# A DLRM tower on one core: one-hot instructions over 3 rows of 171 row numbers, and low parts in pieces of 256 columns

## What was changed

The row numbers of a pair of tables are laid out by the host as 3 rows of 172, of which 171 are read; a one-hot instruction reads 3 x 171 of them and writes 513 columns instead of 512 (the last column is not used by the matmuls, which read columns 0 to 511). All five pairs are done so. A low part is subtracted in pieces of 256 columns instead of in one instruction of 512 to 1280. In each part but the first two, two of the four terms of the second layer's second half stand ahead of the last turned group instead of one; in the last part ScalarE empties the second layer's bank after the dot products instead of between them.

```diff
+ROW3 = 171
+IDS = 3 * (ROW3 + 1)
+SPLIT_PAIRS = (0, 1, 2, 3, 4)
...
-        ids_cast = sb("ids_cast", [128, (NH + NB) * HALF], i32)
+        ids_cast = sb("ids_cast", [128, (NH + NB) // 2, IDS], i32)
...
-        onehot = sb("onehot", [128, RING, 2, HALF], f32r)
+        onehot = sb("onehot", [128, RING, 2 * HALF + 2], f32r)
...
-                                                  onehot[0:HOT_K, (at + c) % RING, u, :],
+                                                  onehot[0:HOT_K, (at + c) % RING, u * HALF:(u + 1) * HALF],
...
-                    turn_and_layer2(k, 0, p, 1)
+                    turn_and_layer2(k, 0, p, 2)
...
-                    dots_out(k, 1, {1: lambda: layer2_out(q)})
+                    dots_out(k, 1)
+                    layer2_out(q)
...
             def split(j):
                 data = staged(dve, j)
                 dve.wait_ge(split_hi, j + 1)
-                rest(jobs[j][4], data, jobs[j][3]).then_inc(split_lo, 1)
+                for at in range(0, jobs[j][2], 256):
+                    part = slice(at, min(at + 256, jobs[j][2]))
+                    out = rest(jobs[j][4][:, part], data[:, part], jobs[j][3][:, part])
+                out.then_inc(split_lo, 1)
...
-                    ids = ids_cast[0:HOT_K, 2 * j * HALF:(2 * j + 2) * HALF].rearrange("p (u n) -> p u n", u=2)
-                    nc.vector.tensor_scalar(onehot[0:HOT_K, chunk % RING, :, :], ids, row_id[0:HOT_K, row:row + 1],
-                                            None, ALU.is_equal).then_inc(onehot_ready, 1)
+                    if j in SPLIT_PAIRS:
+                        ids = ids_cast[0:HOT_K, j, :].rearrange("p (a b) -> p a b", a=3)[:, :, 0:ROW3]
+                    else:
+                        ids = ids_cast[0:HOT_K, j, 0:2 * HALF]
+                    out = onehot[0:HOT_K, chunk % RING, 0:2 * HALF + (j in SPLIT_PAIRS)]
+                    nc.vector.tensor_scalar(out, ids, row_id[0:HOT_K, row:row + 1], None, ALU.is_equal)\
+                      .then_inc(onehot_ready, 1)
```

More of the change, by code:

```diff
@@ L290, in load_ids @@
             def load_ids(half, first, last):
-                src = ids_hot[bass.ds(half, 1), first * HALF:last * HALF]
-                return sp.dma_start(ids_cast[:, first * HALF:last * HALF],
-                                    bass.AP(src.tensor, src.offset, [[0, 128], [1, (last - first) * HALF]]))
+                a, b = first // 2, last // 2
+                src = ids_hot[bass.ds(half, 1), a * IDS:b * IDS]
+                return sp.dma_start(ids_cast[:, a:b, :], bass.AP(src.tensor, src.offset, [[0, 128], [1, (b - a) * IDS]]))
             def load_cast(part, half):
@@ L1073 @@
     ids_tiles = ids.transpose(1, 4, 0, 2, 3, 5).reshape(TILE, 2 * NHALF, TABLES)
-    ids_hot = ids[..., LOOK].transpose(0, 2, 5, 3, 4, 1).reshape(NHALF, (NH + NB) * HALF)
+    ids_hot = ids[..., LOOK].transpose(0, 2, 5, 3, 4, 1).reshape(NHALF, (NH + NB) // 2, 2 * HALF)
+    ids_hot = _np.pad(ids_hot, ((0, 0), (0, 0), (0, IDS - 2 * HALF)))
+    for j in SPLIT_PAIRS:
+        ids_hot[:, j] = _np.pad(ids_hot[:, j, 0:3 * ROW3].reshape(NHALF, 3, ROW3), ((0, 0), (0, 0), (0, 1))).reshape(NHALF, IDS)
+    ids_hot = ids_hot.reshape(NHALF, -1)
     dense = a["r_dense_features"].reshape(NHALF // 2, SPG, 2, GPH, D).transpose(0, 2, 4, 1, 3).reshape(NHALF, D, HALF)
```

## What the kernel has to compute

```python
e = jnp.stack([tbl_t[ids[:, t]] for t in range(26)], axis=1)      # (2048, 26, 128)
sd = jnp.einsum('bfd,bd->bf', e, r_dense_features)
ss = jnp.einsum('bfd,bgd->bfg', e, e)
iu, ju = jnp.triu_indices(26, k=1)
z = jnp.concatenate([r_dense_features, sd, ss[:, iu, ju]], axis=1)
h = jnp.concatenate([z, r_dense_features], axis=1)                # (2048, 607)
h = jnp.maximum(h @ W_top1 + b_top1, 0.0)                         # 512
h = jnp.maximum(h @ W_top2 + b_top2, 0.0)                         # 256
y = h @ W_top3
```

## Where the time went without the edit

| | |
|---|---|
| median of 3 runs (lowest to highest) | 393.63 us (387.7 to 395.8) |
| profiled execution: time, span | 390.62 us, 388.8 us |
| busy share of the span: PE, DVE, ACT, POOL | 88%, 65%, 47%, 71% |
| chain that ended last | POOL 62%, issue 19%, PE 15%, ACT 2% |
| gathers (L418) | x260, 276.7 us busy, mean 1064 ns; 80.7 us idle before them, 79.0 of it issue |
| one-hot instructions (L884) | x326, 148.2 us busy, mean 511 ns |
| 186 to 229 us: busy PE, DVE, ACT, POOL | 41.97, 30.55, 21.10, 33.03 us of 43 |
| 12 to 60 us: busy PE, DVE, ACT, POOL; clock | 30.47, 28.34, 21.20, 38.55 us of 48; 0.82 |

### Its profile

The page is one execution under the profiler, slowest core; times in us unless marked ns, Lnnn a source line. Parts: engine busy times, 40 slices in busy tenths (PEclk is TensorE's granted clock), DMA queues, the critical chain, the costliest instruction groups (busy, mean ns, idle before and its releaser), DMA issues.

```text
span 388.8 us, 10410 instructions
## 1 busy us (share of the span) xinstructions
PE 343.2 (88%) x4277; PEld 332.8 (86%) x4277; DVE 254.7 (65%) x598; ACT 180.8 (47%) x383; POOL 277.5 (71%) x268
## 2 busy tenths in 40 slices
PE   0559627997799999999999999999999999999987
PEld 0559616996699998999899989999899989999887
DVE  5477545994379753994399565985299457944353
ACT  2434733426352464428363465337352646246453
POOL 6888877877777777777777777877777777777000
PEclk9988875999999999999999999999999999999999
DMA  7997642834234523643253423552253434452000
GB/s 183 248 240 185 217 124 55 209 83 158 82 91 125 163 56 83 141 141 96 80 124 95 160 58 97 134 167 56 83 134 97 147 83 97 118 166 52 20 3 1
DMA packets 39227, 45.21 MB, mean 116 GB/s; under 512 B 26348, under 2 KB 30597, under 8 KB 38157
## 3 DMA queue, kind: packets, MB, share of 16 engines
q1 hardware_dynamic: 30861, 27.50, 26.0%
q0 software_dynamic: 8320, 17.06, 16.4%
HBM read 39.68 MB, written 4.85 MB: 115 GB/s over the span
## 4 chain that ended last, share of the span: by engine, by line
POOL 62%; issue 19%; PE 15%; ACT 2%; DMA 1%; DVE 0%; POOLq 0%
POOL emb L418 62%; PE misc_ps L533 4%; PE hot_ps L448 3%; PE dots_ps L448 2%; PE dots_ps L489 1%; PE hot_ps L489 1%; PE hot_ps L533 1%; PE turn_ps L533 1%; PE misc_ps L588 1%; PE turn_ps L467 1%; ACT dots L717 1%; DMA emb<-tbl,index 1%; DMA index<-ids_tiles 0%; ACT embT L717 0%; PE dots_ps L533 0%
## 5 line engine op out<-in xcount | busy, mean ns | idle before, releaser
L418 POOL DMA_INDIRECT emb<-tbl,index x260 | 276.7, 1064 | 80.7 <-issue 79.0
L884 DVE TENSOR_SCALAR onehot<-ids_cast,row_id 125x512 fp32r<-125x512 int32 x326 | 148.2, 511 | 3.9 <-DMA ids_cast<-ids_hot 3.5
L448 PE MATMUL hot_ps<-onehot,hot_hi 125*128 125x256 f32 x256 | 66.1, 296 | 16.8 <-DVE hot_lo L857 12.7
L448 PEld LDWEIGHTS hot_ps<-onehot,hot_hi 125*128 125x128 f32 x256 | 51.5, 201 | 17.3 <-issue 12.6
L448 PE MATMUL hot_ps<-onehot,hot_lo 125*128 125x256 f32 x256 | 64.9, 291 | 0.0
L448 PE MATMUL dots_ps<-onehot,hot_hi 125*128 125x256 f32 x256 | 62.3, 284 | 1.6 <-DVE onehot L884 1.6
L448 PE MATMUL dots_ps<-onehot,hot_lo 125*128 125x256 f32 x256 | 62.1, 283 | 0.0
L467 PE MATMUL turn_ps<-ident,emb 128*128 128x128 f32 x260 | 39.9, 284 | 18.7 <-DMA emb<-tbl,index 14.8
L717 ACT ACTIVATE embT<-turn_ps 128x512 f32<-128x512 f32 (+1 forms) x64 | 38.9, 643 | 36.3 <-PE turn_ps L467 36.2
L853 DVE COPY dots<-hot_ps 32x208 f32<-32x208 f32 x60 | 21.9, 365 | 46.5 <-PE hot_ps L489 45.1
L717 ACT ACTIVATE embT<-hot_ps 128x256 f32<-128x256 f32 x46 | 26.1, 678 | 55.9 <-PE hot_ps L448 55.9
(11 more groups left out here) (129 smaller groups left out, 554.9 us busy)
## 6 DMA issues: line engine op xcount, KB each, us to landing
ids_cast<-ids_hot SPq DMA_DIRECT2D x8, 1024.0 KB, 4.9
spill<-dots SPq DMA_DIRECT2D x28, 169.0 KB
emb<-tbl,index POOLq DMA_INDIRECT x260, 2.5
ids_cast<-ids_hot SPq DMA_DIRECT2D x10, 256.0 KB, 3.4
dots<-tbl SPq DMA_DIRECT2D x3, 448.0 KB
pairs_all<-tbl SPq DMA_DIRECT2D x3, 448.0 KB
dense<-dense_t SPq DMA_DIRECT2D x9, 128.0 KB, 2.1
h<-tbl SPq DMA_DIRECT2D x2, 448.0 KB
```

The lines of the kernel that those rows point to most:

```text
L418: pool.indirect_dma_start(emb[:, t, n * D:(n + 1) * D], None, tables[table], bass.IndirectOffsetOnAxis(index[:, t, table:table + 1], 0)).t ...
L448: mm = nc.tensor.matmul(ps[:, 0:HALF], table[:, c * D:(c + 1) * D], onehot[0:HOT_K, (at + c) % RING, u, :], start=(c == 0 and side == 0), ...
L884: nc.vector.tensor_scalar(onehot[0:HOT_K, chunk % RING, :, :], ids, row_id[0:HOT_K, row:row + 1], None, ALU.is_equal).then_inc(onehot_read ...
```

## On the chip

Slower: a run takes 4.8% more time than it did.

The kernel became slower: 409.61 us (409.02 to 410.64) against 392.45 us of the kernel before in the same comparison, a ratio of 1.048 with a 95% interval of 1.0424 to 1.0536. The profiled span went from 388.8 to 408.2 us.

The account below looks back on a forecast made before the run. The prediction took GpSimd's gathers to set the end, with TensorE nearly as full. Terms of -6 us (first part), -4 (gather waits) and +7 (TensorE standing) gave about -3 us: 390.5 us, range 382 to 398.

Parts of the forecast that it names:

- the gathers' delay: GpSimd's gathers: 0.95 us when VectorE writes no one-hots, 1.16 us while it does, 1.98 us beside the first low part.
- GpSimd's gain: Gathers of a part: about 13 of 32 at 0.95 instead of 1.16 us, saving GpSimd some 2.5 us a part.
- the price of the slower one-hots: End of each one-hot stage: one-hots at about 0.61 us make TensorE stand 1 us, 7 us in seven parts.
- strongest way to the other side: One-hot stage: at 0.67 us each, 34 need 22.8 us, TensorE loses over 3 us a part, near 403 us; slower 0.13.
- 6 us were counted as won: First part: of the 9.2 us that TensorE waits for gathers, 6 us won, since slower VectorE work delays its tables.
- short pieces to let gathers in between: VectorE's long subtractions: cut into short pieces, they should let GpSimd's gathers in between; no separate size given.
- The 0.64 us a part: Steady parts: TensorE waits for gathers 3.2 us in five parts; about 4 us in all was counted as gain.

## Looking back

### Why the prediction was wrong

**The main cause.** A one-hot instruction of VectorE writes one chunk into a ring of 8 tiles, and TensorE multiplies with it. Over 3 rows of 171 the instruction takes 0.657 us in place of 0.40, and TensorE uses a chunk every 0.48. Of a part's 42 chunks VectorE writes 8 ahead and 34 while TensorE reads. The lead lasts 9.3 us; from there TensorE runs at VectorE's 0.65 us a chunk, and its one-hot stage lasts 24.26 us instead of 20.25, 4.0 us more in each of six parts; in the second part it is 6.4 us more. With these one-hots alone, nothing else changed, the kernel took 408.83 us (1.0396 of the kernel before); with everything but them 392.79 us (0.9996).

**What held.** The prediction read the gathers' delay as VectorE's fast form (0.40 us for 512 columns) keeping GpSimd out, and the odd rows as ending that form. That the rows end it and that the delay goes with it are both shown: with the rows the gathers beside one-hots fell from 1.16 to 0.94 us; with the same 513 columns in one row the one-hots were back at 0.41 us and the gathers at a mean of 1065 ns. It also said that TensorE could take little of GpSimd's gain, since it was nearly as full. That was not put to the test, as TensorE itself became slower: GpSimd saved 16.0 us of busy time and waited 26.9 us for copies that come after TensorE's work.

The Trainium skill's page "VectorE: DVE Perf Modes", section "What auto-detection actually checks", says that a form with two read ports is taken when a single source and the destination lie in SBUF and their outermost dimensions are both even or equal. The three runs agree: one row of 512 against 512 and one of 513 against 513 took 0.41 us each, 3 rows against 513 columns 0.66. The Trainium skill's page "SBUF — State Buffer", section "Who interferes with whom", says that such an instruction, where it was issued first, shuts GpSimd out until it ends, and that the form with one port does not. The 1.16 and 0.94 us of the gathers agree. With the first 8 of 34 one-hots in the slow form and 26 in the fast form on end behind them, a gather took 8.84 to 12.57 us, the length of some twenty or more of the 26, so there the wait was not that of one instruction, and the measurement decides.

**The step that failed: the price of the slower one-hots.** The prediction let TensorE stand 1 us at the end of each one-hot stage, 7 us in seven parts; it stood 4.0 us in six of them and 6.4 in the second, 30.5 in all. The 23.5 us between are more than the 19 us by which the kernel missed the forecast. Two of its numbers were off. It took 0.61 us for a one-hot, from the rate of a subtraction of 1024 columns; eight on end take 5.33 us, and 34 times the missing 0.047 us is 1.6 us. And it let VectorE start its 34 with TensorE, while in both kernels VectorE starts 1.27 us later, since it first empties the last banks of dot products (198.55 against 197.28 us before, 206.19 against 204.92 after). 1.27 + 22.34 us and 0.65 for the last chunk give 24.26. With 34 at 0.61 us, a start together and 0.61 for the last chunk the same sum is 21.35, 1.1 us over 20.25 and near the 1 us that was estimated; the rate adds 1.6 and the late start 1.27. In the second part VectorE starts 3.8 us late. The prediction's own strongest way to the other side, 256 more columns at 0.27 us on top of the measured 0.40, gave 0.67 us a one-hot and 403 us. It started from a row of the instruction itself rather than of another operation, and was nearly right on the rate; the late start is missing there too.

**The first part.** 6 us were counted as won, since TensorE waits there for gathers; 1.6 us were. The gathers did come sooner: the 37th began at 55.03 instead of 59.61 us, and TensorE no longer waits for them. But VectorE writes the first part's one-hots at 0.66 us too, between the low parts that TensorE needs. The two halves of the change do not add up: the second part's one-hots began at 70.92 us before, at 67.56 with the one-hots in rows alone, at 67.61 with the pieces and the moves alone, and at 69.32 with all. A low part of 1024 columns takes 1.42 us in four pieces and 1.22 whole. With slow one-hots VectorE has few pauses there to make that up: its fourth run of eight one-hots began at 34.13 us with the rows alone and at 35.65 with the pieces too.

The prediction expected short pieces to let gathers in between. With fast one-hots the gather beside the first low part took 1.18 us with pieces and 1.98 without. Beside two low parts on end, behind slow one-hots, one took 3.64 us with pieces and 3.07 without.

**The steady parts.** The 0.64 us a part that TensorE waited for gathers is gone, as forecast. Of the 4.0 us that the stage lost, 1.2 came back in the rest of the part, about twice what was counted, so that a part took 45.5 instead of 42.7 us. With the one-hots in rows alone it was 1.0.

**What would have come out with the lead respected.** With only the last 18 of the 34 chunks in the slow form, the one-hot stage lasted 21.11 us and the kernel took 387.19 us, 0.9902 of the kernel before (0.9841 to 0.9963). So the loss is not the price of the slow form as such but of its rate beyond the ring's lead. With only the first 8 of the 34 in it TensorE lost nothing in the stage (20.20 us), yet the kernel took 425.67 us: one gather a part took 8.8 to 12.6 us beside the 26 fast one-hots that ran on end behind them, and TensorE waited 34.2 us for gathers.

What stays open: the first part is read from one profile of each kernel, and why half of the change wins more there than all of it is seen only as far as these 1.5 us of VectorE go. Nor does a run show what decides whether a gather passes fast one-hots that run on end.

### What to carry to other kernels

Freeing an engine by slowing its neighbour pays only as far as the neighbour has slack where it feeds a third: compare the slowed producer's rate with its consumer's over the whole stage, with the buffers' lead and the true start of both, before counting what the freed engine gains. Price a changed instruction from its own row plus the added columns, not from another operation's rate. A TensorE that the profile shows as 100% busy can be waiting: count its matmuls in a window, or look at the spacing of their starts.

### What the runs showed of the hardware

- A free-running one-hot costs 0.657 us for 513 columns in the slow form and 0.41 us in the fast one, so the fast form gives 1.6 times the speed at this size.
- Fast one-hots that wait for a ring between each other let a gather through in at most 1.28 us in the stages read here. Beside 26 on end one took 8.84 to 12.57 us in each of seven parts. Running on end is not enough for that: in the first part gathers passed runs of eight in 1.28 us, and in the second part, with all one-hots fast, four passed a run of 34 in 1.25 to 1.29 us before one took 4.45. What decides, no run here shows.
- Subtractions with both inputs in SBUF hold a gather up as well: 1.98 us beside one of 1024 columns, 3.07 beside two on end, 3.64 beside eight pieces of 256, against 0.94 alone. Beside four pieces one took 1.18.
